# Inverse standard deviations computed on ScalarE instead of GpSimd, two normalisations moved to VectorE, and TensorE's order changed

### What does this kernel compute?

```python
h = layernorm(x) * (1 + ca) + sa                    # norm 1: over the 128 channels of a token
z = h @ W_in1.T                                     # 384 channels for the convolution, 4 step sizes dt
c = prelu(causal_conv(z, conv_w, 4 taps) + conv_b)  # x (4 heads of 64), B (64), C (64)
Y = scan(x, softplus(dt) * A, B, C, chunks of 128)  # state space scan, four chunks a sequence
hg = gelu(h @ W_in2.T) * Y                          # gated
x = x + ga * (layernorm(hg) * ln_g + ln_b) @ W_in3.T  # norm of 256 channels
h = layernorm(x) * (1 + cb) + sb                    # norm 2
p = softmax(h @ Wg.T); top 2 of 8 experts, weights normalised
x = x + gb * sum_e(weight_e * ((a_e * sigmoid(b_e)) @ Wo.T + bo))   # (a_e, b_e) = h @ W1[e] + b1[e]
# layernorm(v) = (v - mean(v)) / sqrt(var(v) + 1e-5)
```

### Which lines change?

Norm 1, the norm of the gated sequence and norm 2 take their inverse deviation as `exp(-0.5 * ln(var + eps))` in two ScalarE instructions. VectorE subtracts the mean and multiplies by the inverse deviation, for norm 1 (`normalise1`) and norm 2 (`normalise2`); the tiles of negated means, shifts and variances plus epsilon go away. In VectorE's step `residual` moves ahead of `weights(1)`, and `weights(2)` moves behind `norm2_stats_and_place` and `carry_state(1)`. In TensorE's step `gelu_in(0)` changes places with `conv_x(1)`, to behind scan 1, and `conv_bc` comes in halves one place earlier. In ScalarE's step `slope_bc` and `copy_h2t` move ahead of the second Gelu. The first batch's norm 1, in the setup stage, stays as it was.

```diff
             top.enter_context(nc.semaphore(n)) for n in ("dve_fa", "var1_ready", "rstd1_made", "rstd1_ready", "xn_ready"))
+        g.eps = sb("eps", [P, 1])
         g.always = top.enter_context(nc.semaphore("always"))
...
-            def pow_rstd(src, dst, ready, done, n):
-                pool.wait_ge(ready, n + 1)
-                pool.tensor_tensor(dst[:, :], src[:, :], g.neg_half[:, :], ALU.pow).then_inc(done, 1)
-
-            def pow_rstd_shift(neg_mean, src, dst, shift, ready, made, done, used, n):
-
-                wait(pool, used, n)
-                pow_rstd(src, dst, ready, made, n)
-                pool.wait_ge(made, n + 1)
-                pool.tensor_tensor(shift[:, :], neg_mean[:, :], dst[:, :], ALU.mult).then_inc(done, 1)
-
             def split_h(f, r, q):
...
                 if has(b, -1):
-                    pow_rstd_shift(nmean2, var2, rstd2, shift2, var2_ready, rstd2_made, rstd2_ready, xn2_ready, b - 1)
-                if has(b, -1):
                     modulate2(*at(b, r, q, -1))
-                if has(b, 3):
-                    pow_rstd_shift(nmean1, var1, rstd1, shift1, var1_ready, rstd1_made, rstd1_ready, xn_ready, b + 3)
                 if has(b, 2):
...
                     bias_xr(b, r, q)
-                    pow_rstd(var, rstd, var_ready, rstd_ready, b)
                 if has(b, -2):
...
-            def norm1(f, r, q):
-                act.wait_ge(rstd1_ready, f + 1)
-                act.wait_ge(xa_loaded[q], 16 * r + 16)
-
-                wait(act, xt_done, f)
-                for c in range(NC):
-                    last = act.activation(xn[:, c, :], xa[q][:, c, :], ACT.Identity, bias=shift1[:, c:c + 1],
-                                          scale=rstd1[:, c:c + 1])
-                last.then_inc(xn_ready, 1)
-
-            def norm2(t, r, q):
-                settle()
-                act.wait_ge(x1_ready, t + 1)
-                act.wait_ge(rstd2_ready, t + 1)
-
-                wait(act, xm2_ready, t)
-                settle()
-                for c in range(NC):
-                    x1 = g.x1s[:, bass.ds(t, 1), c * D:(c + 1) * D].rearrange("p o d -> p (o d)")
-                    last = act.activation(xn2[:, c, :], x1, ACT.Identity, bias=shift2[:, c:c + 1],
-                                          scale=rstd2[:, c:c + 1])
-                last.then_inc(xn2_ready, 1)
+            def inverse_std(mean_var, log, dst, ready, logged, done, used, n):
+                act.wait_ge(ready, n + 1)
+
+                wait(act, done, n)
+                wait(act, used, n)
+                act.activation(log[:, :], mean_var[:, :, 1], ACT.Ln, bias=g.eps[:, 0:1]).then_inc(logged, 1)
+                act.wait_ge(logged, n + 1)
+                act.activation(dst[:, :], log[:, :], ACT.Exp, scale=-0.5).then_inc(done, 1)
...
                 act.activation(h2_t[:, :], ps_t[:, :], ACT.Copy).then_inc(h2t_ready, 1)
+
+            def copy_ext(t, r, q):
                 act.wait_ge(h2_ready, t + 1)
...
                     copy_cst(*f)
                     grown(*f)
                 if has(b, -1):
-                    norm2(*t)
+                    inverse_std(mv2, log2, rstd2, var2_ready, log2_ready, rstd2_ready, xn2_ready, t[0])
                 if has(b, 1):
                     gelu(*f, 0)
                     slope_x(*f, 0)
                     lower_arg(*f, 0)
+                    slope_bc(*f)
+                if has(b, -1):
+                    copy_h2t(*t)
+                if has(b, 1):
                     gelu(*f, 1)
                 act.preload_act_table_set("natural_log_exp_and_others")
                 if has(b, 2):
                     step_exp(*a)
                     step_ln(*a)
-                if has(b, 1):
-                    slope_bc(*f)
+                if has(b, 3):
+                    inverse_std(mv1, log1, rstd1, var1_ready, log1_ready, rstd1_ready, xn_ready, n[0])
                 if has(b, -1):
-                    copy_h2t(*t)
-                if has(b, 3):
-                    norm1(*n)
+                    copy_ext(*t)
+                if has(b, 0):
+                    inverse_std(mv, log_h, rstd, var_ready, log_ready, rstd_ready, x1_ready, b)
                 if has(b, 1):
                     decays(*f)
                     slope_x(*f, 1)
...
                 if has(b, 2):
                     x_t(*a)
                 if has(b, 1):
-                    gelu_in(*f, 0)
+                    conv_x(*f, 1)
                     sums_t(*f)
                 if has(b, 0):
                     scan(b, r, q, 1)
                     new_state(b, r, q, 1)
                 if has(b, 1):
-                    conv_x(*f, 1)
+                    gelu_in(*f, 0)
+                    conv_bc(*f, (0, 1))
                 if has(b, 0):
                     scan(b, r, q, 2)
                     new_state(b, r, q, 2)
                 if has(b, 2):
                     project_dt(*a)
                 if has(b, 1):
-                    conv_bc(*f, (0, 1))
+                    conv_bc(*f, (2, 3))
                 if has(b, 0):
                     scan(b, r, q, 3)
                 if has(b, -1):
                     h2_tr(*t)
                 if has(b, 1):
                     gelu_in(*f, 1)
-                    conv_bc(*f, (2, 3))
                 if has(b, 0):
                     turn_back(b, r, q)
                 if has(b, -1):
...
             def norm1_stats(f, r, q):
-                begin("fa", N_FA * f)
+                begin("fa", f + 1)
                 dve.wait_ge(xa_loaded[q], 16 * r + 16)
...
                 if not isinstance(f, int):
-                    dve.compute_val(N_FA * f + 1)
+                    dve.compute_val(f + 2)
+                    dve.compute_val(f)
                 dve.wait_ge(always, 1)
                 seen("fa", dve_fa)
-                own("fa", dve_fa, aggregate(stat1, mv1))
-
-                wait(dve, rstd1_ready, f)
-                dve.tensor_scalar(nmean1[:, :], mv1[:, :, 0], -1.0, None, ALU.mult)
-                dve.tensor_scalar(var1[:, :], mv1[:, :, 1], EPS, None, ALU.add).then_inc(var1_ready, 1)
-                ended("fa", N_FA)
+
+                wait(dve, xn_ready, f)
+                aggregate(stat1, mv1).then_inc(var1_ready, 1)
+                ended("fa", 1)
+
+            def normalise1(f, r, q):
+                dve.wait_ge(rstd1_ready, f + 1)
+
+                wait(dve, xt_done, f)
+                for c in range(NC):
+                    last = dve.tensor_scalar(xn[:, c, :], xa[q][:, c, :], mv1[:, c, 0:1], rstd1[:, c:c + 1],
+                                             ALU.subtract, ALU.mult)
+                last.then_inc(xn_ready, 1)
...
                 own("b", dve_b, last, apart=True)
-                own("b", dve_b, aggregate(stat, mv))
                 wait(dve, rstd_ready, b)
-                dve.tensor_scalar(var[:, :], mv[:, :, 1], EPS, None, ALU.add).then_inc(var_ready, 1)
+                aggregate(stat, mv).then_inc(var_ready, 1)
...
                 if has_t:
-                    begin("n2", N_N2 * t)
+                    begin("n2", t)
                     x1 = x1_of(t)
...
                     seen("n2", dve_n2)
-                    link("n2", dve_n2, aggregate(stat2, mv2))
+
+                    wait(dve, xn2_ready, t)
+                    aggregate(stat2, mv2).then_inc(var2_ready, 1)
+                    ended("n2", 1)
                 if has_s:
...
                     link("place", dve_place, dve.tensor_scalar(m2[:, :, C_IDX], g.token[:, :], 1.0, None, ALU.add))
-                if has_t:
-                    seen("n2", dve_n2)
-
-                    wait(dve, rstd2_ready, t)
-                    dve.tensor_scalar(nmean2[:, :], mv2[:, :, 0], -1.0, None, ALU.mult)
-                    dve.tensor_scalar(var2[:, :], mv2[:, :, 1], EPS, None, ALU.add).then_inc(var2_ready, 1)
-                    ended("n2", N_N2)
                 if has_s:
...
+            def normalise2(t, r, q):
+                x1 = x1_of(t)
+                if not isinstance(t, int):
+                    dve.compute_val(t + 1)
+                dve.wait_ge(always, 1)
+                dve.wait_ge(rstd2_ready, t + 1)
+
+                wait(dve, xm2_ready, t)
+                for c in range(NC):
+                    last = dve.tensor_scalar(xn2[:, c, :], x1[:, c * D:(c + 1) * D], mv2[:, c, 0:1], rstd2[:, c:c + 1],
+                                             ALU.subtract, ALU.mult)
+                last.then_inc(xn2_ready, 1)
+
             def step(b, r, q):
...
                     weights(b, r, q, 0)
                 if has(b, -2):
                     list_rows(*s)
+                if has(b, -1):
+                    residual(*t)
                 if has(b, 0):
                     weights(b, r, q, 1)
                     decay_c(b, r, q)
                 if has(b, 1):
                     sums_out(*f)
-                if has(b, 0):
-                    weights(b, r, q, 2)
-                if has(b, -1):
-                    residual(*t)
```

(22 more changed lines are left out.)

### What did one profiled run look like?

The page is one execution under the profiler, slowest core; times in us unless marked ns, Lnnn a source line. Parts: engine busy times, 40 slices in busy tenths (PEclk is TensorE's granted clock), DMA queues, the critical chain, the costliest instruction groups (busy, mean ns, idle before and its releaser), DMA issues. The chain is left out here.

```text
span 786.4 us, 19082 instructions
## 1 busy us (share of the span) xinstructions
PE 616.2 (78%) x5034; PEld 531.9 (68%) x5034; DVE 538.7 (68%) x2106; ACT 508.7 (65%) x1259; POOL 497.1 (63%) x533
## 2 busy tenths in 40 slices
PE   6669898888988988988988987413999999999500
PEld 3567677676767766766766866312999999998500
DVE  3446677667677667677677557542889998988555
ACT  3577867777677667767767664122888888887510
POOL 2303436677677677676687666672677777777754
PEclk9789989989989989989989987655999999999955
DMA  5144333433432432432432334025777777776389
GB/s 188 51 134 122 97 98 93 125 122 82 132 113 84 136 120 71 143 112 80 135 110 73 122 106 115 25 69 134 180 204 197 197 204 201 202 196 184 92 311 330
DMA packets 89634, 107.95 MB, mean 137 GB/s; under 512 B 11330, under 2 KB 66244, under 8 KB 87540
## 3 DMA queue, kind: packets, MB, share of 16 engines
q1 hardware_dynamic: 70708, 81.68, 36.8%
q0 software_dynamic: 8768, 18.24, 6.5%
q10 hardware_dynamic: 10112, 7.49, 3.0%
HBM read 77.27 MB, written 23.80 MB: 129 GB/s over the span
## 5 line engine op out<-in xcount | busy, mean ns | idle before, releaser
L1642 POOL DMA_INDIRECT pair_out<-yb,target x144 | 145.9, 1013 | 60.7 <-issue 43.6
L733 POOL DMA_INDIRECT lists<-ext,pos x128 | 128.4, 1003 | 35.3 <-issue 34.4
L675 POOL TENSOR_TENSOR rstd<-var,neg_half 128x4 f32<-128x4 f32 x47 | 48.2, 1025 | 99.0 <-DVE var L1308 57.5
L825 ACT ACTIVATE seg<-csb,cs 128x128 f32<-128x128 f32 x256 | 81.3, 391 | 31.4 <-DVE wts L1269 20.9
L90 PE MATMUL bank<-hs_hi,w_up_hi 128*128 128x256 f32 x288 | 88.3, 307 | 0.7
L92 PE MATMUL bank<-hs_hi,w_up_lo 128*128 128x256 f32 x288 | 81.7, 284 | 0.0
L91 PE MATMUL bank<-hs_lo,w_up_hi 128*128 128x256 f32 x288 | 81.6, 283 | 0.0
L90 PE MATMUL bank<-tap_x_hi,h_hi 128*128 128x256 f32 x256 | 81.1, 317 | 0.0
L1717 PE MATMUL bank<-wo_sb,act_t 128*128 128x128 f32 x576 | 76.6, 276 | 3.5 <-DVE act_t L1761 3.4
L91 PE MATMUL bank<-tap_x_lo,h_hi 128*128 128x256 f32 x256 | 77.8, 304 | 0.0
L92 PE MATMUL bank<-tap_x_hi,h_lo 128*128 128x256 f32 x256 | 77.3, 302 | 0.0
(11 more groups left out here) (261 smaller groups left out, 1844.8 us busy)
## 6 DMA issues: line engine op xcount, KB each, us to landing
w1b<-w SPq DMA_DIRECT2D x72, 258.0 KB
csb<-cs_rows SPq DMA_DIRECT2D x16, 1024.0 KB, 4.7
xb<-lists SPq DMA_DIRECT2D x72, 132.0 KB
pair<-pair_out SPq DMA_DIRECT2D x16, 512.0 KB, 10.1
ecs<-ecs_rows SPq DMA_DIRECT2D x32, 192.0 KB, 3.5
xa<-u SPq DMA_DIRECT2D x16, 256.0 KB, 3.8
xr<-u SPq DMA_DIRECT2D x16, 256.0 KB, 3.1
c_both<-bc_t SPq DMA_DIRECT2D x32, 128.0 KB, 2.4
```

Source lines behind the costliest of these rows:

```text
L675: pool.tensor_tensor(dst[:, :], src[:, :], g.neg_half[:, :], ALU.pow).then_inc(done, 1)
L733: pool.indirect_dma_start(out=g.lists, out_offset=bass.IndirectOffsetOnAxis(ap=pos[q][:, k, c:c + 1], axis=0), in_=ext[:, c, :], in_offset ...
L825: last = act.activation(seg[c % 2][:, h, :], csb[q][:, m, :], ACT.Relu, bias=cs[q][:, m:m + 1])
L1642: pool.indirect_dma_start(out=g.pair_out, out_offset=bass.IndirectOffsetOnAxis(ap=target[q][:, s:s + 1], axis=0), in_=yb[q][:, s, :], in_o ...
```

### What were the times without the change?

| what | value |
|---|---|
| median of 3 runs | 788.51 us (788.14 to 790.76) |
| the profiled execution | 788.31 us, span 786.4 us |
| busy in the span | PE 616.2 us (78%), DVE 538.7 us (68%), ACT 508.7 us (65%), POOL 497.1 us (63%) |
| power for the inverse deviations, POOL, x47 | 1025 ns each |
| norms 1 and 2, ACT, 128x128, x64 for line 795 | 482 ns each |

### What was expected?

The prediction took TensorE (PE) to bound the mixer before, with VectorE mostly setting the pace after. Steps going from 28.4 to 26.1 us, over about 15 steps, gave 788.5 - 34 = 754.5 us; predicted 755 us, 80% range 736 to 776 us.

### Did it help?

The kernel now needs 7.2% less time.

| what | before | after |
|---|---|---|
| median | 789.63 us (788.14 to 794.09, 4 runs) | 732.36 us (729.97 to 738.23, 4 runs) |
| ratio after to before | | 0.9277, 95% interval 0.9208 to 0.9346 |
| span of the profiled execution | 786.4 us | 731.8 us |
| PE, DVE, ACT, POOL busy | 616.2, 538.7, 508.7, 497.1 us | 600.1, 549.2, 478.2, 427.5 us |

The kernel became 57 us faster. The prediction had the direction right, and its gain of 34 us was too small: 732.36 us lies under its range of 736 to 776 us.

A forecast was written before the change was run, and what follows sets the result against it.

The forecast's parts named there:

- the long gap: Mixer step on TensorE: the first Gelu product waits 2.6 us for VectorE's residual; part of the convolution would fill it.
- the short one: Mixer step on TensorE: the router product waits 1.3 us for ScalarE's copy; an earlier copy would remove this.
- the new wait ahead of the scan's second chunk: TensorE, mixer step: decay of C, pushed back 1.11 us by the residual, leaves an estimated 0.6 us of waiting.
- a step of 26.1 us paced by VectorE: Mixer step after the change: VectorE's parts add up to about 26.1 us, and VectorE mostly sets the pace.
- new normalising instructions: VectorE, mixer step: eight added instructions, an estimated 1.6 to 2.2 us, while five small ones go.
- VectorE's wait for the sloped B and C: VectorE, mixer step: a wait of 2.77 us that should mostly go.
- the two new waits of TensorE: TensorE, mixer step: short new waits before turning back and before the ranks; no separate size given.
- the clock: TensorE, mixer step: matmuls behind the long gap ran slowly; a shorter gap gives back an estimated 1 us.
- the step before: Mixer's steady step in the kernel before the change, taken as about 28.4 us.
- the reach: Gain of 2.3 us a step over about 15 mixer steps, 34 us; fill, experts and join stay.
- The way to the other side: Mixer: GpSimd delays normalising instructions, late weights 2 holds the scan; 29 us steps, about 797 us; chance of slower 0.06.

### Why the prediction had the direction right and the size wrong

**Main cause.** The gain comes from the order of the work; the new place of the norms adds nothing to it in net. With the three new orders alone and the powers left on GpSimd, the kernel took 725.7 us against 787.8 us beside it; with the new norms alone it took 780.1 us. Within the orders, ScalarE's early copy for the router and early slope of B and C were worth about 20 us (768.8 us, 0.9755 of the time before). The new orders of TensorE and VectorE were worth about 43 us more, and with them went TensorE's wait for the residual, 2.5 us in every step, and the slower clock behind it. That wait went because the first Gelu product came later and the residual came earlier. In the changed kernel either one alone would have done: with TensorE's order put back it took 734.0 us, with VectorE's put back 730.5 us, neither trace has the wait, and neither time differs from 732.4 us.

**Right: the long gap goes, and most of the short one.** The prediction took 2.6 us and 1.3 us a step of TensorE's waiting as what could be won. The first is gone from the trace after. The second stands in 5 of some 12 steps, at 4.3 us in all from 100 to 420 us; in two steps it was still 1.2 us, and these took 26.8 and 27.1 us at a granted clock of 0.94.

**Wrong: the new wait ahead of the scan's second chunk.** The prediction had 0.6 us there, for the decay of C. From 100 to 420 us TensorE waited 0.5 us in all at the product that reads it, which is nothing a step. The wait is not absent by the order alone: with the three orders and the old norms it was 4.2 us in 11 steps, 0.4 us each. Why the new norms take it away is open.

**Wrong, and the largest error: a step of 26.1 us paced by VectorE.** The prediction added up VectorE's parts to 26.1 us. The step measured 25.4 us with the stalls of VectorE at the loop's head, and mostly 24.2 to 24.5 us without. VectorE was busy for 261.49 of the 320 us from 100 to 420 us, which is 20.8 us a step, and TensorE for 296.46 us, which is 23.5 us, so TensorE still set the pace. The new normalising instructions were sized rightly: four of them took 1.11 us, eight some 2.2 us a step, at the top of the estimate of 1.6 to 2.2 us. VectorE's wait for the sloped B and C went down from 32.3/11 = 2.9 us to 11.6/10 = 1.2 us, as "mostly go" said. The sum around them was too long. The prediction does not list its parts, so where it was too long is known only in part. The short instructions of softplus and router choice start 0.11 us apart where they alternate between two chains, while their rows show 0.17 to 0.19 us each. And the decay of C became shorter, from 1.37 to 0.95 us, once it no longer ran beside GpSimd's decay of x. Of the two new waits of TensorE that the prediction named, the one for the ranks came (7.1 us in 11 steps) and the one before turning back did not.

**Mis-sized: the clock.** The prediction had 1 us a step coming back. TensorE's busy time fell from 25.1 to 23.5 us a step, so it was 1.6 us, at a granted clock of 0.97 instead of 0.91. In the kernel before, the matmuls behind the long gap ran at half pace in some steps. Its timeline there:

```profile
338.07 0.66 PE L1076 MATMUL bank<-ident,xn 128*128 128x128 f32 x4
341.40 0.77 PE L90 MATMUL bank<-h_hi,w_hi 128*128 128x512 f32 x1 [2.68 <-DVE x1s L1321]
341.97 0.63 PE L91 MATMUL bank<-h_lo,w_hi 128*128 128x512 f32 x1
342.40 0.63 PE L92 MATMUL bank<-h_hi,w_lo 128*128 128x512 f32 x1
```

The same products in the kernel after:

```profile
317.35 0.50 PE L90 MATMUL bank<-h_hi,w_hi 128*128 128x512 f32 x1
317.69 0.40 PE L91 MATMUL bank<-h_lo,w_hi 128*128 128x512 f32 x1
317.92 0.39 PE L92 MATMUL bank<-h_hi,w_lo 128*128 128x512 f32 x1
```

They start 0.43 us apart behind the gap (342.40 - 341.97), the pace of the lower level of 1.2 GHz, and 0.23 us apart in the kernel after, at the 2.4 GHz level. The Trainium skill's page "TensorE: Matmul & The Clock Gate" (The HAM clock gate) says that the throttled clock is the default and that activity releases it; the two traces agree, with 0.91 granted where the gaps are and 0.97 where they are gone.

**Mis-sized: the step before and the reach.** The prediction took 28.4 us for a step. Most steps alternate between 28.4 and 29.7 us, and 28.9 us is the mean. It also took nothing for the drain, where 5.7 us more went, net of a later start. That part is the new norms' work: from the last output product to the experts' first instruction on VectorE it was 45.6 us before, 45.0 us with the orders alone, 38.8 us with the norms alone and 39.1 us with both, since the last norm 2 no longer waits for GpSimd to finish placing rows. The sum by the prediction's terms was (28.4 - 26.1) x 15 = 34 us. The traces give (28.9 - 25.4) x 14 + 5.7 = 54.7 us.

**The way to the other side did not come.** GpSimd did not hold up the normalising instructions for long: a group of four took 1.11 us. What did cost time was not in the prediction: VectorE stood still three times for 3.5 us at the head of the loop. The three steps with a stall took 29.4 + 28.3 + 27.9 us, against 3 x 24.35 us for their neighbours, which is 12.5 us.

**The norms do not add to the orders in net.** 725.7 us without the new norms and 732.4 us with them have ratios whose intervals overlap (0.9162 to 0.9239, and 0.9208 to 0.9346), so that they cost time is likely and not shown. Two effects work against each other. The norms shorten the drain by 45.0 - 39.1 = 5.9 us, and the stalls at the loop's head, which only the four kernels with the new norms have, take 12.5 us. Without the stalls the changed kernel would take an estimated 732.4 - 12.5 = 720 us, less than the orders alone. With the old orders it is the same: the norms alone made most steps 27.4 to 27.7 us long, in place of 28.4 to 29.7 us, and three steps with a stall, of 32.8, 30.9 and 31.5 us, used that up. The new norms also shorten the path to the router's input (TensorE waited 13.9 us for it without them, and not at all with them), take 54 us of work off GpSimd (481.6 to 427.5 us busy) and 27 us off ScalarE (505.2 to 478.2 us), and put 16 us on VectorE (533.4 to 549.2 us).

### What carries over to other kernels?

When the busiest engine waits once in each step for a chain of another engine, look first for other work of its own to put in front of the wait, or move the awaited part ahead in the other engine's list: either was enough here, and moving arithmetic between engines was worth 1.1% by itself, nearly all of it in the drain, since stalls used up what the steps won. A gap on TensorE can cost more than its length, since the matmuls behind it may run at the lower clock. Where an engine's instructions overlap in the timeline, do not add up their durations: take the distance between their starts.

### What did the runs show that was not expected?

- **A stall of VectorE at the head of a loop.** The four kernels with the new norms have it, of 3.4 to 3.6 us, at each of the three times that the mixer's loop goes back to its start. The four without them have none. The queue of instructions moved 40 packets in the first kind and 26 in the second. In the changed kernel it moved three in each of the stretches with a stall (200 to 206, 253 to 260 and 306 to 312 us); in the kernel with the orders alone it moved none from 200 to 318 us, which is almost five steps inside the loop, and in the kernel before none from 215 to 363 us. So in the first kind the rounds of the loop seem to fetch instructions again, and in the second not. Why is open: the kernels with the new norms run only 46 more instructions on VectorE in the whole program (2152 against 2106), and moving the loop by 16 instructions in a kernel with the old norms changed nothing.
- **GpSimd and VectorE slow each other.** In the kernel before, three decays of x on GpSimd (128x256) took 3.31 us while VectorE worked on weights and the decay of C (337.84 to 339.20 us). With the three orders alone they took 2.15 us and were over at 275.38 us, before the decay of C started at 275.85 us. Timeline of GpSimd, kernel before, and then the kernel with the orders alone:

```profile
336.36 3.31 POOL L696 TENSOR_TENSOR xd<-xc,dec_in 128x256 f32<-128x256 f32 x3
```

```profile
273.23 2.15 POOL L696 TENSOR_TENSOR xd<-xc,dec_in 128x256 f32<-128x256 f32 x3
```

VectorE's decay of C had a median of 1362 ns in the kernel before and with ScalarE's order alone, and 951 ns in the changed kernel. All instructions in question have two inputs in SBUF. The Trainium skill's page "SBUF — State Buffer" (Who interferes with whom) says that a VectorE instruction with two SBUF inputs contends with a GpSimd instruction that reads SBUF; the traces agree, with 1362 ns against 951 ns.

- **A logarithm and an exponential need no table of their own here.** ScalarE loads two tables a step before and after, of 1.28 us each, and the two small instructions of an inverse deviation take 0.28 and 0.20 us. Timeline of ScalarE, kernel after:

```profile
318.31 0.28 ACT L766 ACTIVATE log<-mv,eps 128x4 f32<-128x4 f32 x1
318.62 0.20 ACT L768 ACTIVATE rstd<-log 128x4 f32<-128x4 f32 x1
318.84 1.28 ACT L834 ACT_TABLE_LOAD   x1
320.14 0.60 ACT L834 ACTIVATE u_t<-bank 128x512 f32<-128x512 f32 x1
```

The power on GpSimd that they replace took 1.03 us in the kernel before. The Trainium skill's page "ScalarE: Activation LUTs" (Table sets: the hidden batching unit) says that one set holds both functions; the trace agrees, since no load stands between them.
